# Half-size gates in the slots, paired feature products in routing, and two sequences in each turn of the loop

**Profiler page.** How to read it: one execution, slowest core, us unless ns; L and a number is a source line. 1 busy time by engine, 2 the same in 40 slices (tenths; PEclk the granted TensorE clock), 3 DMA queues, 4 the chain that set the end, 5 groups by cost and what they waited for, 6 DMA issues and landing times. The chain is left out here.

```text
span 8030.8 us, 122663 instructions
## 1 busy us (share of the span) xinstructions
PE 7292.0 (91%) x47742; PEld 4230.0 (53%) x47902; DVE 4779.2 (60%) x9348; ACT 3394.8 (42%) x6915; POOL 1780.1 (22%) x2690
## 2 busy tenths in 40 slices
PE   6999998999989999999999999999999999999999
PEld 3646455464554645546465464654645546455464
DVE  5565655656656566564665646656566665656546
ACT  3352543525436253352533525345253452534425
POOL 2212222122211222112221122212212122122221
PEclk9999999999999999999999999999999999999999
DMA  3011221212112021120221202222022220212102
GB/s 75 19 32 31 38 42 22 34 25 38 42 24 44 14 38 42 30 41 16 33 42 30 41 15 33 43 38 43 6 33 43 38 43 6 34 42 38 43 8 36
DMA packets 337771, 268.59 MB, mean 33 GB/s; under 512 B 213521, under 2 KB 276369, under 8 KB 337097
## 3 DMA queue, kind: packets, MB, share of 16 engines
q1 hardware_dynamic: 337148, 260.09, 17.1%
HBM read 48.71 MB, written 42.02 MB: 11 GB/s over the span
## 5 line engine op out<-in xcount | busy, mean ns | idle before, releaser
L1928 ACT ACTIVATE pre<-ps 128x512 f32<-128x512 f32 (+3 forms) x3072 | 1274.8, 493 | 737.2 <-PE ps L1916 731.9
L1853 DVE TENSOR_REDUCE sa_nm<-ps 128x2 f32<-128x1024 f32 (+4 forms) x1280 | 1390.6, 1115 | 290.3 <-PE ps L1834 138.1
L1916 PE MATMUL ps<-sa_qs,sa_ks 99*128 99x512 bf16 (+3 forms) x3072 | 801.9, 335 | 79.4 <-ACT pre L1928 58.5
L1935 POOL TENSOR_SCALAR_AFFINE_SELECT pre<-pre 128x512 f32<-128x512 f32 x512 | 325.9, 637 | 1711.1 <-ACT pre L1928 1708.5
L1834 PE MATMUL ps<-sa_ks,sa_qs 96*128 96x512 bf16 (+3 forms) x2560 | 638.8, 324 | 51.7 <-DVE sa_nm L1853 34.3
L1948 PE MATMUL ps<-pre,sa_va 128*17 128x512 f32 (+3 forms) x6144 | 645.6, 492 | 8.2 <-POOL pre L1935 8.2
L1916 PEld LDWEIGHTS ps<-sa_qs,sa_ks 99*128 99x128 bf16 x3072 | 258.8, 98 | 658.2 <-ACT pre L1928 474.3
L716 PE MATMUL ps<-rep,stack 128*32 128x512 f32 x4608 | 515.9, 598 | 8.6 <-DMA rep<-paths 8.4
L330 PE MATMUL ps<-identb 128*128 128x512 bf16 x1856 | 466.1, 394 | 22.8 <-ACT dr_z L1168 10.5
L962 POOL TENSOR_TENSOR A<-paths 128x256 f32<-128x256 f32 x384 | 268.1, 726 | 778.5 <-DVE paths L1134 778.5
L1834 PEld LDWEIGHTS ps<-sa_ks,sa_qs 96*128 96x128 bf16 x2560 | 243.7, 99 | 234.9 <-DVE sa_nm L1853 69.0
(11 more groups left out here) (370 smaller groups left out, 14083.3 us busy)
## 6 DMA issues: line engine op xcount, KB each, us to landing
sa_qs<-sa_parts SPq DMA_DIRECT2D x288, 128.0 KB, 4.8
sa_ks<-sa_parts SPq DMA_DIRECT2D x288, 128.0 KB, 5.9
x<-in_x SPq DMA_DIRECT2D x17, 1024.0 KB, 5.6
rep<-paths SPq DMA_DIRECT2D x128, 128.0 KB, 2.4
bounce<-paths SPq DMA_DIRECT2D x32, 512.0 KB, 2.9
out_y<-x SPq DMA_DIRECT2D x32, 512.0 KB, 3.0
rep<-paths SPq DMA_DIRECT2D x128, 127.9 KB, 3.1
rep<-paths SPq DMA_DIRECT2D x128, 127.8 KB, 3.1
```

The costliest lines, as they stand in the source:

```text
L1853: nc.vector.tensor_reduce(nm[:, g % 2, op.c, op.t, op.j:op.j + op.heads], cols, AX.X, ALU.max, negate=True).then_inc(s.slot_free, 1)
L1916: last = nc.tensor.matmul(bank[:, off:], ks[0:QROWS, g % NBUF, j, kt * P:(kt + 1) * P], qs[0:QROWS, g % NBUF, j, n * BANK + off:(n + 1) * ...
L1928: nc.scalar.activation(pt[:, gs % 2, j, off:BANK], ring_bank(ring_use(gs, j))[:, off:], ACT.Exp, scale=RATIO).then_inc(s.ring_out, 1)
L1935: nc.gpsimd.affine_select(block, block, [[0, GH], [1, P]], ALU.is_ge, 0.0, base=0, channel_multiplier=-1).then_inc(s.masked, 1)
```

**Old kernel.**

| | before |
|---|---|
| time, median of 3 runs | 8044.31 us (8039.78 to 8051.16) |
| profiled execution: time, span | 8032.48 us, 8030.8 us |
| TensorE (PE) busy | 7292.0 us, 91% |
| VectorE (DVE) busy | 4779.2 us, 60% |
| ScalarE (ACT) busy | 3394.8 us, 42% |
| GpSimd (POOL) busy | 1780.1 us, 22% |
| mean granted TensorE clock | 0.965 of full speed |

**Reference program.**

```python
router_feat = jnp.concatenate([hidden_states] + feats, axis=-1)
h1 = jax.nn.silu(router_feat @ r_w1 + r_b1)
logits = (h1 @ r_w2 + r_b2).reshape(B, L, H, 4)
p = jax.nn.softmax(logits, -1)
p = p * (1.0 - 4.0 * FLOOR) + FLOOR
mixed = sum((p[..., i:i + 1] * outs[i] for i in range(4)))
```

```python
topk_vals, topk_idx = jax.lax.top_k(route_logits, TOP_K)
topk_w = jax.nn.softmax(topk_vals, axis=-1)
alpha = jnp.sum(topk_w[..., None] * jax.nn.one_hot(topk_idx, Sn, dtype=x.dtype), axis=-2)
slot_input = jnp.einsum('bts,btd->bsd', alpha, x)
slot_wsum = alpha.sum(axis=1) + 1e-08
gi = (slot_input / slot_wsum[..., None]).reshape(Bn * Sn, D)
...
out = jnp.einsum('bts,bsd->btd', alpha, slot_values)
```

**Change tried.** Three things at once.

- Slots: the weights `alpha` are made by token halves (one fused comparison and product in place of two operations), the gather of each half starts when its half is made, and the weights' transposes move, one half between the two halves of the gather, the other behind the gate products. Warm-up products go from 30 to 17 in one call and from 3 + 5 to none in the middle of the other.
- Routing: features and their weight rows are stored twice, on partitions 0 to 55 and 64 to 119, and the feature products of two units are issued in pairs, one on each set of rows; the hidden units have six PSUM banks in place of four; softmax, and the weighing of the first half of the tokens, are done by halves within `route`; ten warm-up products stand at its end.
- Loop: each turn runs two sequences, 8 turns in place of 16.

```diff
+SIDE = P // 2
+                    (k.rw1[SIDE:SIDE + FEATS, 2, :], w["rw1"][D:D + FEATS]),
...
+def weigh_path(nc, m, i, n):
+    tn, gn = T // NB, T * H // NB
+    path = (m.local_tm, m.mid_tm, m.delta_tm, m.v_tm)[i][:, n * tn:(n + 1) * tn, :].rearrange("p t (h d) -> p (t h) d", h=H)
+    return nc.vector.tensor_tensor(path, path, m.prob[:, n * gn:(n + 1) * gn, i:i + 1].to_broadcast([P, gn, DH]), ALU.mult)
...
+                for u in range(HC + 3):
+                    hidden(u)
+                exponentials(0)
+                for u in range(HC + 3, NB * HC):
+                    hidden(u)
+                exponentials(1)
...
-                last.then_inc(s.feats, 1)
+                settle(last)
+                nc.vector.tensor_copy(both[:, :, SIDE:SIDE + FEATS], F).then_inc(s.feats, 1)
                 for n in range(NB):
...
+                    if n:
+                        weigh_path(nc, m, PATHS - 1, 0)
...
+                    if n == 0:
+                        settle(gates)
+                        for i in range(PATHS - 1):
+                            weigh_path(nc, m, i, 0)
...
+                def from_features(u):
+                    for v in (u, u + 1):
+                        n, cols, out, hid = unit(v)
+                        rows = slice(SIDE * (v % 2), SIDE * (v % 2) + FEATS)
+                        pe.wait_ge(s.ft, n + 1)
+                        nc.tensor.matmul(out, k.rw1[rows, 2, hid], FT[rows, cols], start=False, stop=True).then_inc(s.h1_ps, 1)
...
-                for u in range(NB * HC):
-                    n, cols, out, hid = unit(u)
-                    pe.wait_ge(s.ft, n + 1)
-                    nc.tensor.matmul(out, k.rw1[0:FEATS, 2, hid], FT[:, cols], start=False, stop=True).then_inc(s.h1_ps, 1)
-                    if u + 3 < NB * HC:
-                        from_hidden(u + 3)
-                    if u == HC + 1:
-                        partial_logits_of(0)
+                from_hidden(4)
+                from_features(0)
+                from_features(2)
+                from_hidden(5)
+                from_features(4)
+                from_hidden(6)
+                partial_logits_of(0)
+                from_hidden(7)
+                from_features(6)
                 gather_logits_of(0)
+                from_hidden(8)
+                from_hidden(9)
+                from_features(8)
                 partial_logits_of(1)
-                gather_logits_of(1).then_inc(s.logits, 1)
+                gather_logits_of(1)
+                keep_warm(nc, k, ps[:, SPARE, :], 10)
...
-                for n in range(NB):
-                    for i in range(PATHS):
...
+                for i in range(PATHS):
+                    weigh_path(nc, m, i, 1).then_inc(s.part, 1)
...
-                    keep_warm(nc, k, ps[:, 7, :], 30)
+                    keep_warm(nc, k, ps[:, 7, :], 17)
...
-                    keep_warm(nc, k, ps[:, 3, :], 3)
                     for u in range(HALVES):
                         project_key_pe(nc, k, ps, s, pe, u)
-                    keep_warm(nc, k, ps[:, 3, :], 5)
...
+                for n in range(NB):
+                    pe.wait_ge(s.alpha, n + 1)
+                    for t in range(n * (BANK // P), (n + 1) * (BANK // P)):
+                        for a in range(HALVES):
+                            last = nc.tensor.matmul(ps[:, 6, a * SLOTS:(a + 1) * SLOTS], k.xn[:, t, a * P:(a + 1) * P],
+                                                    alpha[:, t, :], start=(t == 0 and a == 0), stop=(t == T - 1),
+                                                    skip_group_check=True)
+                    if n == 0:
+                        turn_gates(0)
...
                 last.then_inc(s.gates, 1)
+                turn_gates(1)
...
+                    settle(nc.vector.scalar_tensor_tensor(alpha[:, tiles, :], left[:, tiles, :], NEG, alpha[:, tiles, :],
+                                                          ALU.is_equal, ALU.mult))
...
-        with nc.Fori(0, SEQS) as b:
-            sequence(nc, k, ps, s, stacked, bounce, ones_rows, y_view[b], next_x_view[b])
+        with nc.Fori(0, SEQS // IN_TURN) as b:
+            for i in range(IN_TURN):
+                sequence(nc, k, ps, s, stacked, bounce, ones_rows, y_turns[i][b], x_turns[i][b])
```

More of the change, by code:

```diff
@@ L25 @@
 SEQS, L, D = 16, 1024, 256
+IN_TURN = 2
 T = L // P
@@ L61, in chain_of, with unused @@
     return settle
+USES = {}
+def unused(name):
+    USES[name] = USES.get(name, 0) + 1
+    return f"{name}_{USES[name]}"
 def bc(ap, n):
@@ L101, in sb @@
         def sb(name, shape, dt=F32):
-            return tmp.enter_context(nc.sbuf_tensor(name, shape, dt))
+            return tmp.enter_context(nc.sbuf_tensor(unused(name), shape, dt))
         taps = sb("su_taps", [P, (MID_STEPS + LOCAL_STEPS) * GROUPS])
@@ L913, in sb @@
         def sb(name, shape):
-            return tmp.enter_context(nc.sbuf_tensor(name, shape, F32))
+            return tmp.enter_context(nc.sbuf_tensor(unused(name), shape, F32))
         AT5 = sb("dr_at5", [P, 2, H, P])
@@ L1188, in delta_rule @@
     clear(nc, s)
-PARTIAL = (7, 0)
+PARTIAL = (0, 1)
+UNIT_BANKS = (2, 3, 4, 5, 6, 7)
+LOGITS, SPARE = 6, 7
+def weigh_path(nc, m, i, n):
+    tn, gn = T // NB, T * H // NB
+    path = (m.local_tm, m.mid_tm, m.delta_tm, m.v_tm)[i][:, n * tn:(n + 1) * tn, :].rearrange("p t (h d) -> p (t h) d", h=H)
+    return nc.vector.tensor_tensor(path, path, m.prob[:, n * gn:(n + 1) * gn, i:i + 1].to_broadcast([P, gn, DH]), ALU.mult)
 def route(nc, k, m, ps, s):
@@ L1197, in sb @@
         def sb(name, shape):
-            return tmp.enter_context(nc.sbuf_tensor(name, shape, F32))
-        F = m.feats
+            return tmp.enter_context(nc.sbuf_tensor(unused(name), shape, F32))
+        F, both = m.feats, k.xn[:, :, 0:SIDE + FEATS]
         var = sb("ro_var", [P, T, 4 * H])
-        FT = sb("ro_ft", [FEATS, L])
+        FT = sb("ro_ft", [SIDE + FEATS, L])
         h1T = sb("ro_h1", [P, HC, L])
@@ L1206, in route, with groups @@
         partial = sb("ro_partial", [P, L])
+        def groups(n):
+            return slice(n * (T * H // NB), (n + 1) * (T * H // NB))
         def feature(first, n):
@@ L1213, in _, with hidden, exponentials @@
             def _(act):
+                def hidden(u):
+                    n, c = u // HC, u % HC
+                    rows = P if c < HC - 1 else HLAST
+                    act.wait_ge(s.h1_ps, u + 1)
+                    nc.scalar.activation(h1T[0:rows, c, n * BANK:(n + 1) * BANK], ps[0:rows, UNIT_BANKS[u % len(UNIT_BANKS)], :],
+                                         ACT.Silu, bias=k.rb1[0:rows, c:c + 1]).then_inc(s.h1, 1)
+                def exponentials(n):
+                    act.wait_ge(s.shifted, n + 1)
+                    nc.scalar.activation(lg[:, groups(n), :], lg[:, groups(n), :], ACT.Exp).then_inc(s.exp, 1)
                 for n in range(NB):
                     act.wait_ge(s.ft_ps, n + 1)
-                    nc.scalar.activation(FT[:, n * BANK:(n + 1) * BANK], ps[0:FEATS, n, :], ACT.Copy).then_inc(s.ft, 1)
-                for n in range(NB):
[L1218 to L1226, removed]
+                    nc.scalar.activation(FT[:, n * BANK:(n + 1) * BANK], ps[0:SIDE + FEATS, n, :], ACT.Copy).then_inc(s.ft, 1)
+                for u in range(HC + 3):
[4 more added lines that the diff above has]
+                exponentials(1)
             @block.vector
@@ L1243, in _ @@
                     last = nc.vector.tensor_scalar(feature(first, n), feature(first, n), 1.0 / DH, None, ALU.mult)
-                last.then_inc(s.feats, 1)
+                settle(last)
+                nc.vector.tensor_copy(both[:, :, SIDE:SIDE + FEATS], F).then_inc(s.feats, 1)
                 for n in range(NB):
+                    tiles, half = slice(n * (BANK // P), (n + 1) * (BANK // P)), groups(n)
                     dve.wait_ge(s.partial_ps, n + 1)
                     nc.vector.tensor_copy(partial[:, n * BANK:(n + 1) * BANK], ps[:, PARTIAL[n], :]).then_inc(s.partial, 1)
-                dve.wait_ge(s.logits, 1)
@@ L1251, in _ @@
[L1251 to L1260, removed]
+                    if n:
+                        weigh_path(nc, m, PATHS - 1, 0)
+                    dve.wait_ge(s.logits, n + 1)
@@ new lines, in _ @@
+                    nc.vector.tensor_tensor(lg[:, half, :].rearrange("p (t h) c -> p t (h c)", h=H),
+                                            ps[:, LOGITS, 0:T * H * PATHS].rearrange("p (t n) -> p t n", t=T)[:, tiles],
+                                            k.rb2[:].unsqueeze(1).to_broadcast([P, BANK // P, H * PATHS]), ALU.add).then_inc(s.read, 1)
+                    dve.wait_ge(s.read, n + 1)
+                    settle(nc.vector.tensor_reduce(red[:, half], lg[:, half, :], AX.X, ALU.max))
@@ new lines, in _ @@
+                    nc.vector.tensor_tensor(lg[:, half, :], lg[:, half, :], bc(red[:, half], PATHS), ALU.subtract).then_inc(s.shifted, 1)
```

(103 more changed lines are left out.)

**Outcome.** The kernel now needs 3.2% less time.

The changed kernel takes 7782.57 us (median of 4 runs, 7779.07 to 7789.17) against 8042.05 us for the kernel before in the same series: a ratio of 0.9676, 95% interval 0.9656 to 0.9695, or 259 us less. The forecast was 7850 us with a range down to 7800.

The account below looks back on a forecast made before the run. A sequence was taken as stages with barriers, so savings in a stage reach the end. Routing and mixing 128, slots 38 and loop 28 sum to 194 us: 8044 less 194 gives 7850 us, between 7800 and 7915.

Parts of the forecast that it names:

- Paired feature products: In routing, ten feature products on alternate row halves overlap and cost about five: 3.5 to 4.5 us less per sequence.
- Routing and mixing, 8 us per sequence: Paired products, plus 3.5 to 4 us from overlapped softmax and weighing and a shorter tail: 128 us in all.
- Mixing's start beside the weighing: At mixing's entry, the remaining half of the weighing runs beside first-half transposes; within the 3.5 to 4 us term.
- The extra activation-table loads: The added table loads were claimed to fall into ScalarE's idle time.
- Slots, 1.2 us for each call: Gather starts about 1 us earlier; gate turning leaves the path, another 1 us, partly hidden: 38 us in all.
- The loop, 28 us: Without the jump, TensorE follows the turn-end barrier within a microsecond: 3.5 us in eight of sixteen boundaries.
- The slower end that was named: Lower clock in slots without warm-up, pairs not overlapping, table loads open: +4.5 us per sequence, 8117 us; slower 0.02.

**Why the prediction was wrong.**

The direction was right and the saving too small: 194 us were forecast, 259 measured. The main cause of the saving is the shorter routing stage, 35.0 us per sequence instead of 42.7: with routing and mixing alone changed, warm-up products included, the kernel became 178 us faster (149 to 207), ratio 0.9779. What made the saving larger than forecast is a gain that the forecast left out: TensorE spent less time at its lower clock of 1.2 GHz, 18.6 us per sequence instead of 34.1. The work itself saved no more than forecast, by the estimate below: more in the first slot network, less in routing and mixing.

**The step that failed: the sum counted only work and waits.** The clock stood in it only as a way to lose, through the warm-up products taken away. But filling or closing idle time of TensorE also speeds up the products behind it. With ten warm-up products put into the old kernel's 4.2 us of idle time before mixing, and nothing else changed, it ran at 0.9951 of its time, 39 us less; taken out of the new kernel they cost 42 us, and the first 96 mixing instructions, which are the same, took 13.1 us on average instead of 10.96. A line through the 128 sequence times of eight traces against their time at 1.2 GHz, with an offset for each kernel, gives an estimate of 0.38 us of length per microsecond at the lower clock; the granted clocks of the 69 executions measured in the experiments give 0.37 in the same way. By it the 15.5 us per sequence are worth 5.9 us, 94 us in all, and the work itself 10.1 us, 161 us in all; together 255 us, the difference of the profiled stages. So without the clock the 194 us would have been too much, not too little. This split is an estimate; that the clock matters is measured by the two warm-up runs.

**Paired feature products: right.** Five products' time, 3.5 to 4.5 us per sequence, was forecast. With the pairs put on the same rows, routing grew from 35.0 to 39.2 us, and eight of these instructions from 1.99 to 3.70 us. One reading behind it was off: the 0.13 us of a full-height instruction, with which the overlapping ones were compared, was taken where part of the time ran at the lower clock; at the upper one the same instructions take 0.11 us (10.96 us for 96).

**Routing and mixing, 8 us per sequence: a little low as a total, too high for the work.** 9.1 us were measured, but with less time at 1.2 GHz among them, 7.9 us less in the two stages. At 0.38 us each that is 3.0 us, so that some 6 us are left for the work, an estimate again. Routing lost 7.7 us and mixing 1.4 us, and the latter comes with 3.7 us less at 1.2 GHz. Mixing's start beside the weighing shows no gain of its own: its products follow one another and set its length. The extra activation-table loads held TensorE up nowhere in the sequence looked at, as forecast, though VectorE waited 1.1 us for an exponential behind one of them.

**Slots, 1.2 us for each call: right in the second, low in the first.** With the slot part alone the kernel ran at 0.9896 of the old time, 84 us less against 38 forecast; the second call lost 1.2 us and the first 3.9. The error was to carry the second call's number to the first. In the second, VectorE waits 0.91 us for an exponential behind a table load, and the key projections hide part of what is won. In the first neither is so: fused and half-size steps start the gather 2.3 us earlier (4.31 us after the search begins instead of 6.65) and the gate products 2.5 us earlier, and 3.6 us less at 1.2 GHz come on top, some 1.4 us by the estimate of 0.38.

**The loop, 28 us: right within its interval.** Alone it gave 22 us (12 to 34). TensorE's idle time at a boundary falls from 4.66 to 0.30 us without the jump, better than the 1 us assumed; the jumps that stay leave 4.14 to 5.20 us, where it was 4.14 to 4.76. In the kernels with the longer turn the projections and the delta rule are longer by 1.3 to 2.5 us on average. That is not the longer turn alone: with only the slots or only the routing changed they are 1.2 and 1.9 us longer as well, with 3.0 and 4.3 us more of their time at 1.2 GHz. In the kernels with the longer turn the clock covers only part (0.2 to 2.6 us more of their time at 1.2 GHz); that TensorE's start, from which the stage counts, now comes earlier against VectorE's may be another, which is not shown, and the rest stays open. The Trainium skill, page "Runtime: NRT & Kernel Launch", section "Instruction fetch mechanics", says that a taken branch out of the fetched pages forces a fetch before execution goes on. The trace agrees in that 4.66 us shrink to 0.30 without the jump; that they are a fetch no run here shows.

**The slower end that was named did not come.** It was a fall to the lower clock in the slots, for want of the warm-up products taken away. Without eight of its warm-up products the second slot call spent 1.1 us per sequence at 1.2 GHz, as before, and the first, with 17 instead of 30, 1.9 us instead of 5.6.

What stays open is why attention, with the same instructions, had time at 1.2 GHz in 14 sequences before and in 2 after. With the slots or the routing changed alone it was 6 and 5, with the loop alone 14. With the warm-up products put into the old kernel it was 11, and with them taken out of the new one 11 as well. Each count is of one profiled execution. The stage is reached at other times and after other work in each of these kernels; no run separates the time from the work.

**What to carry to other kernels.**

Where TensorE idles for 2 to 4 us before a stream of products, price the products behind the wait at the lower clock too, and look at the granted clock stage by stage: ten products that nobody reads were worth some 40 us here, once the real work could not fill the gap. Before a change is credited or blamed for a stage that it does not touch, compare only the executions of that stage that ran at the same clock. And measure a repeated helper's wait in every call, not in one, because the same steps may wait for different engines.

**What was not expected of the hardware.**

Unchanged attention took 174.3 to 174.6 us in each of eight kernels wherever the granted clock stayed at 2.4 GHz, and 1.5 to 2.5 us more on average wherever it did not; what looks like the effect of an edit elsewhere goes with the clock. A drop and no drop come behind nearly the same waits, as the timelines of the same place in sequence 8 of the two kernels show. Before, with the drop:

```profile
4373.06 0.34 PE L1834 MATMUL ps<-sa_ks,sa_qs 96*128 96x384 bf16 x1 [0.89 <-DVE sa_nm L1853]
...
4374.42 1.03 PE L1916 MATMUL ps<-sa_qs,sa_ks 99*128 99x512 bf16 x2 [0.74 <-DMA sa_qs<-sa_mrow]
...
4376.10 1.06 PE L1834 MATMUL ps<-sa_ks,sa_qs 96*128 96x512 bf16 x2
```

After, without it:

```profile
4235.80 0.34 PE L1898 MATMUL ps<-sa_ks,sa_qs 96*128 96x384 bf16 x1 [0.89 <-DVE sa_nm L1917]
...
4237.03 0.60 PE L1980 MATMUL ps<-sa_qs,sa_ks 99*128 99x512 bf16 x2 [0.61 <-DMA sa_qs<-sa_mrow]
...
4237.92 0.60 PE L1898 MATMUL ps<-sa_ks,sa_qs 96*128 96x512 bf16 x2
```

The idle times before are 0.89 and 0.74 us in one and 0.89 and 0.61 us in the other; the same two products then take 1.03 us or 0.60 us.
